# Three moves in instruction order in the routing stage of a transformer decoder layer

**Trace summary.** One profiled execution on the slowest core, in us unless ns is written; L12 is line 12 of the kernel. 1 busy time (PEld: TensorE's weight loads), 2 busy tenths in 40 slices (PEclk: granted clock), 3 DMA queues, 4 the chain that ended last, 5 costly groups with the idle time before them and its releaser, 6 DMA issues.

```text
span 977.4 us, 28477 instructions
## 1 busy us (share of the span) xinstructions
PE 828.6 (85%) x10852; PEld 555.0 (57%) x10852; DVE 658.6 (67%) x1552; ACT 446.7 (46%) x755; POOL 326.4 (33%) x338
## 2 busy tenths in 40 slices
PE   2999989999999989998997788778875599999991
PEld 1655545555555555555554565555553489888781
DVE  6668667777777777777753468686877276666661
ACT  0332245555555555555564244435442165655561
POOL 5110001111111111111112241646586147677666
PEclk9999999999999999999999578889888699999996
DMA  5599421312222131312000331315156646667552
GB/s 166 169 221 204 160 90 37 82 36 71 48 62 56 39 74 36 75 34 64 4 4 13 115 108 51 105 44 187 66 167 179 183 79 111 111 111 124 94 87 22
DMA packets 96515, 90.07 MB, mean 92 GB/s; under 512 B 13283, under 2 KB 87984, under 8 KB 96256
## 3 DMA queue, kind: packets, MB, share of 16 engines
q1 hardware_dynamic: 79744, 70.89, 27.1%
q0 software_dynamic: 16640, 17.36, 10.3%
HBM read 46.93 MB, written 38.65 MB: 88 GB/s over the span
## 4 chain that ended last, share of the span: by engine, by line
PE 54%; DVE 24%; issue 8%; DMA 7%; POOL 4%; ACT 1%; SPq 1%; POOLq 0%; ACTq 0%; DVEq 0%
DVE mx L786 11%; PE banks L1413 11%; PE banks L1661 7%; PE banks L1363 5%; PE banks L1339 5%; PE banks L1598 4%; PE banks L1674 3%; PE banks L1328 3%; PE banks L1364 2%; PE banks L1359 2%; PE banks L1386 2%; PE banks L1441 2%; DMA y<-xn,blk_rows 2%; DVE x_rows L963 1%; POOL y L550 1%
## 5 line engine op out<-in xcount | busy, mean ns | idle before, releaser
L786 DVE TENSOR_REDUCE mx<-banks 128x1 f32<-128x320 f32 (+2 forms) x576 | 279.5, 523 | 101.2 <-PE banks L1364 64.2
L1165 ACT ACTIVATE probs<-banks 128x640 f32<-128x640 f32 (+1 forms) x288 | 207.9, 775 | 177.8 <-PE banks L1394 157.6
L1413 PE MATMUL banks<-probs,v 128*32 128x128 f32 (+2 forms) x3840 | 128.7, 269 | 0.5 <-issue 0.3
L1661 PE MATMUL banks<-xT,w_hi 128*128 128x256 f16 x640 | 115.3, 278 | 1.1 <-issue 0.9
L1413 PEld LDWEIGHTS banks<-probs,v 128*32 128x32 f32 x3840 | 89.7, 109 | 27.0 <-issue 4.1
L439 POOL TENSOR_TENSOR x_rows<-x_rows,att 128x256 f32<-128x256 f32 x32 | 23.1, 722 | 226.1 <-DVE att L829 226.1
L1363 PE MATMUL banks<-k_stack,q_stack 128*64 128x128 f16 x768 | 86.9, 237 | 12.1 <-issue 2.4
L1661 PE MATMUL banks<-xT,w_lo 128*128 128x256 f16 x320 | 89.1, 278 | 0.0
L1364 PE MATMUL banks<-k_stack,q_stack 128*64 128x192 f16 (+1 forms) x768 | 86.9, 244 | 1.5 <-issue 1.5
L515 POOL DMA_INDIRECT slots<-rows,slot x64 | 72.6, 1134 | 32.6 <-issue 21.6
L432 POOL DMA_DIRECT2D q_stack<-mT x64 | 32.0, 505 | 153.4 <-DVE mT L806 153.2
(11 more groups left out here) (206 smaller groups left out, 1679.7 us busy)
## 6 DMA issues: line engine op xcount, KB each, us to landing
w_raw<-in_w_all SPq DMA_DIRECT2D x9, 768.0 KB, 5.7
blk_rows<-slots SPq DMA_DIRECT2D x20, 265.0 KB, 3.1
w_raw<-slots SPq DMA_DIRECT2D x20, 265.0 KB, 3.4
k_stack<-qk_parts SPq DMA_DIRECT2D x72, 64.0 KB, 2.2
q_stack<-qk_parts SPq DMA_DIRECT2D x72, 64.0 KB, 2.2
v_rows<-v_out SPq DMA_DIRECT2D x16, 272.0 KB, 5.1
v<-v_rows SPq DMA_DIRECT2D x8, 544.0 KB, 4.6
v<-v_rows SPq DMA_DIRECT2D x16, 272.0 KB, 5.9
```

What stands on the lines that cost most here:

```text
L786: nc.vector.tensor_reduce(mx[:, pair, col:col + 1], WORK[r][:, 0:width], AX.X, ALU.max).then_inc(work_used[r], 1)
L1165: nc.scalar.activation(probs[q % 3][:, 2 * p:2 * p + 2, 0:width], ST[p][:, :, 0:width], ACT.Exp, scale=SCALE).then_inc(exped[p], 1)
L1413: last = nc.tensor.matmul(PO[32 * k:32 * k + 32, bank, at:at + tokens.stop - tokens.start], V[hf][:, which, key_tile, h * VW:h * VW + 32], ...
L1661: last = nc.tensor.matmul(ps[:, base + r, GROUP * m:GROUP * m + GROUP], w[:, e, which, c, P * m:P * m + P], (x_lo if lo else x_hi)[r][:, c ...
```

**Starting point.**

| what | value |
|---|---|
| median of three runs | 979.07 us (978.92 to 979.13) |
| profiled execution, its own time | 979.13 us |
| its span | 977.4 us |
| PE busy in the span | 828.6 us (85%) |
| DVE busy | 658.6 us (67%) |
| ACT busy | 446.7 us (46%) |
| POOL (GpSimd) busy | 326.4 us (33%) |
| 685 to 710 us: PE, DVE, ACT, POOL busy | 20.22, 20.12, 11.31, 14.29 of 25 us |
| granted TensorE clock there | 0.86 of full speed |

**Reference program.**

```python
x = x + attn(layernorm(x))            # 4 x 1024 tokens, 256 wide, 16 heads, block-sparse
x = x + xattn(layernorm(x), ctx, ctx) # 77 context rows, one head of 256
h = layernorm(x)
scores = softmax(h @ gate_w.T)        # 8 experts
top_vals, top_idx = top_k(scores, 2)
y = sum over experts e of combine[:, e] * ((silu(h @ w1[e] + b1[e]) * (h @ w3[e] + b3[e])) @ w2[e] + b2[e])
z = (silu(h @ sw1 + sb1) * (h @ sw3 + sb3)) @ sw2 + sb2   # the shared expert
x = x + y + z
```

**Modification.** Three moves, with nothing added or left out. On GpSimd the scale of the third layernorm is made between the two halves of the step's scatter, in place of after the scatter and the bias add. On ACT the copy of the next half's transposed rows (`xT2`) is put ahead of the cast of the shared expert's hidden values (`shared_h_high`). On TensorE `rank` moves from behind the score products of an odd step to the end of the even step before it.

```diff
-                dispatch(early)
+                dispatch(early[:HALF // 2])
+                norm_scale(n, 2 * n + 2 if not last else 2 * n + 1, var3, mv3, var_eps3, rs3, rstd3)
+                dispatch(early[HALF // 2:])
                 if inner or last:
                     add_shared_bias(n - 1)
-                norm_scale(n, 2 * n + 2 if not last else 2 * n + 1, var3, mv3, var_eps3, rs3, rstd3)
...
                     copy_xT(n - 1, 1 - s, turned3, 1, xT3, [(sx_lo_made, n - 1)] if n > 1 else [], xT3_copied)
+                if not last:
+
+                    copy_xT(n + 1, 1 - s, turned2, 1, xT2[1 - s], [], xT2_copied)
                 if n - LAG >= 0:
                     shared_h_high(n - LAG)
-                if not last:
-
-                    copy_xT(n + 1, 1 - s, turned2, 1, xT2[1 - s], [], xT2_copied)
...
                 last.then_inc(cs_made, 1)
-                if n >= 3 and n % 2 == 1:
-                    rank(n // 2 - 1)
                 if n - LAG >= 0:
                     shared_up(n - LAG, 0)
...
                 if n - LAG >= 0:
                     shared_down(n - LAG)
+                if n >= 2 and n % 2 == 0:
+                    rank(n // 2 - 1)
```

**Predicted.** No engine was taken as full: a relay between DVE, TensorE and ACT, so queue orders decide. 979.1 - 11.1 + 8 + 3.5 + 2 = 981.5, less something for overlap, gave 980.8 us; range 974.5 to 987 us.

**Outcome.** The edit cost 0.80% of the run time.

The changed kernel takes 985.68 us (median of 12 runs, 981.28 to 991.13) against 979.00 us for the kernel before (12 runs, 973.78 to 980.33). The ratio is 1.0080, 95% interval 1.0058 to 1.0101: slower by 0.8%, or about 7.8 us.

A forecast was written before the change was run, and what follows sets the result against it.

The forecast's parts named there:

- the likeliest case: Whole kernel: slower, chance 0.50, against 0.36 for faster and 0.14 for within 0.2%.
- the eight steps: Half-batch steps of cross-attention, routing and shared expert, about 590 to 735 us, where the change was said to act.
- The gain from the early scale: Steps 4 and 6: DVE's waits for GpSimd's scale go, `s_h` starts 7.4 and 3.7 us earlier, 11.1 us gained.
- The loss from the late cast: Steps 2 to 6: the cast waits on ACT behind the `xT2` copy, DVE slips 1.6 us each, 8 us lost.
- The loss from the rank move: Steps 3, 5 and 7: score products come behind `rank`, 3.5 us lost, plus 2 us for TensorE's lower clock.
- the order: Steps 3, 5 and 7: score products queued behind `rank` delay the maximum, 1.2 us each, 3.5 us in all.
- the clock's term: TensorE idle longer ahead of the products in steps 3, 5 and 7, some may run at lower clock: 2 us.
- something less for overlap: The sum of all terms, 981.5 us, was lowered to 980.8 us because the losses would overlap.
- The prediction's own other side: Clock stays high once the two scale waits are gone and part of the ACT slip hides: about 975 us.

**Why the direction and the range were right, and which terms were not.**

The prediction forecast a slower kernel as the likeliest case (a chance of 0.50), 980.8 us with a range from 974.5 to 987; 985.68 us were measured. It placed the eight steps at about 590 to 735 us; by the trace of the kernel before they run from the first maximum at 545.7 to past 747 us.

**The main cause.** Two of the three moves cost more than the third brings, and they cost most in the company of the third, because the waits that it takes away had absorbed a part of their delays. The early scale (the reciprocal square root of the third layernorm, made by GpSimd between its stores) alone makes the kernel 15.2 us faster (965.68 us, ratio 0.9845). Undoing only the late cast in the changed kernel gives 975.13 us, 1.32% or 12.9 us back (ratio 0.9948 against 1.0080), and undoing only the rank move gives 980.53 us, 0.86% or 8.4 us back. So the cast of the shared expert's hidden values behind the copy of `xT2` is the larger loss by its middle value; the intervals of the two overlap, and moved alone the rank products cost more (5.9 against 3.7 us). Both losses are partly direct waits on DVE (1.47 us in five steps for the cast, 2.70 us in three steps for the score products) and partly TensorE at half clock after it stood idle: over five steps its granted clock is 0.78 in the changed kernel and 0.91 with the early scale alone.

**The gain from the early scale.** The prediction took 11.1 us: two waits of DVE for GpSimd's scale (5.56 and 2.99 us) and TensorE's slow products after them. The mechanism was right: both waits are gone, and between the softmax maximum and the shared expert's hidden product (`s_h`) steps 4 and 6 became 7.7 and 3.8 us shorter, 11.5 us in all. Alone the move gave 15.2 us, with an interval from 11.7 to 18.6; its one traced execution was 10.5 us faster than that of the kernel before, so what lies beyond 11.5 us is in no trace and its cause stays open. The prediction left out a collision of GpSimd's bias add with DVE, which had cost about 2 us in each of steps 4 and 6. It went away there because the add runs later, but it came back in steps 2 and 5 (a norm of 3.19 us for 1.37, products of 2.40 and 1.38 us for 0.22), and over five steps DVE was busy 94.2 us in place of 93.1, so in that trace it explains none of the gain. The Trainium skill, "SBUF — State Buffer", section "Who interferes with whom", states that a DVE instruction with two SBUF inputs contends with a GpSimd instruction that reads SBUF, and that issue order decides who blocks. In step 6 of the kernel before the trace agrees with both: the add of 2.35 us began at 694.46, and the DVE product that began at 694.87 ended at 696.90. In step 4 it agrees with the first only: `sx_lo` began at 644.22, 0.32 us ahead of the add, and was the one held up (3.77 us for 1.22), as far as the start times of the two engines can be compared.

**The loss from the late cast.** The prediction took 1.6 us in five steps, 8 us. The wait was 1.47 or 1.48 us in exactly those steps, 7.4 us. But the effect on the time depends on what else is in the kernel: 3.7 us with the copy moved alone (983.08 us), because DVE, arriving later, waited less for GpSimd's scale (1.99 and 0.89 us in place of 5.56 and 2.99) and for TensorE behind it, which gave back 10.3 us in steps 4 and 6; about 13 to 15 us once the scale comes early and there is nothing to wait for. The part beyond 7.4 us goes with a lower clock on TensorE (0.84 over five steps, against 0.91 without the late cast). In step 5 three groups of products that took 4.9 us with the early scale alone took 7.5 us with the late cast added. This clock part was read from the traces and not isolated by a run.

**The loss from the rank move.** The prediction took 1.2 us in each of three steps for the order, set down as 3.5 us, and 2 us in all for the clock: 5.5 us. Moved alone, `rank` (the small products that give each token its place in the expert's list) cost 5.9 us (984.98 us), so the total was near; together with the early scale it cost 10.1 us. What failed is the split: the clock's term was too small and the order's too large. In the kernel before, the products behind the wait for the choice of experts were the shared expert's, which ran under the softmax and could be slow for nothing. The move puts the score products there, on which the maximum waits: 5.1 us in place of 2.8, in all three steps. Of DVE's wait of 2.70 us for them, 2.3 us are what half clock adds to them: 6.9 us in three steps for the clock and 1.2 us for the order, of which the shorter waits for GpSimd gave some back. With 20 products of no use in each of the three waits the kernel took 976.99 us, 8.0 us less than with the rank move alone, and the score products of step 5 were back to 3.1 us. So for this move the clock is the larger part.

**The sum.** The predicted 980.8 us lies 4.9 us below the measured 985.68. The terms were added as if independent, and "something less for overlap" was taken off. That is the step that failed: the runs show the opposite sign. The single effects sum to -0.57%, all three together give +0.80%. The waits for GpSimd were slack for the other two moves, and the first move removed the slack: counted one after the other, the early scale brings 15.2 us, the late cast on top of it costs 14.6 and the rank move on top of both 8.4. For the late cast the times show this beyond their intervals; for the rank move the intervals leave it open, and it rests on the traces (6.3 us more over five steps alone, 9.7 us on top of the early scale). That the range held is in part luck, since a gain that came out 4 us larger was set against losses that came out 9.5 us larger than predicted. The prediction's own other side, about 975 us with the clock staying high, did not happen; that time is reached only with the late cast undone (975.13 us).

**What to carry to other kernels.**

In a relay between engines a wait for an independent engine is slack that hides other delays: when a change removes the wait and adds delays elsewhere, price each delay as if the wait were already gone. Where instructions of two engines hold each other up, moving one can move the stall and not remove it: look at what it meets in its new place. When TensorE must wait for another engine, put first after the wait the products that nobody waits for, because here the ones that came first ran at half clock, and keep the critical ones ahead of the wait. A cast that another engine waits for goes ahead of a copy that is itself waiting.

**What the runs showed of the hardware.**

- With the rank move alone, after a wait of 4.09 us on TensorE, the granted clock was 0.50 of full speed over the next 6 us, the lower of its two levels (1.2 and 2.4 GHz), and the score products took 1.39 + 3.70 us; after 4.48 us of products of no use and a wait of 2.50 us they took 0.78 + 2.35 us. The Trainium skill, "TensorE: Matmul & The Clock Gate", section "HAM oscillation — how this bites in real kernels", describes a kernel whose products restart at the low clock after each wait for data; the trace agrees, with 5.09 us for 2.79 us of score products after a wait for DVE.
- A small DVE product was held up by GpSimd's 2.35 us add to about ten times its own 0.23 us (2.03 us). The profile counts it as DVE busy time, so it doesn't show as a wait, and moving the add moved the stall: with the early scale alone it lengthened three other DVE groups in steps 2 and 5.
- Work of no use on TensorE, with the rank products moved, made the kernel 0.38% faster than the one before (ratio 0.9962, 0.9942 to 0.9981).
